# One-hot tables of a mixture-of-experts kernel turned by DMA instead of TensorE, and half of the top-k moved into the first expert round

### What does this kernel compute?

```python
# x: (64, 128, 128), ctx_1024: (64, 120, 128); 16 heads of 64; 8 experts, I = 512, CAPACITY = 2
def reference(x, ctx_1024, bias, Wq, Wk, Wv, Wp, gate_w, w_gate, w_up, w_down):
    x = x + cross_attention(layernorm(x), ctx_1024, ctx_1024, bias, Wq, Wk, Wv, Wp)
    x = x + ffn(layernorm(x), gate_w, w_gate, w_up, w_down)
    return x

def ffn(x, gate_w, w_gate, w_up, w_down):
    B, S, D = x.shape                              # 64, 128, 128
    E = gate_w.shape[0]                            # 8
    k = S // E * CAPACITY                          # 32 tokens of each expert and batch
    affinity = softmax(einsum('bsd,ed->bse', x, gate_w), axis=-1)
    gating, idx = top_k(affinity.transpose(0, 2, 1), k)
    x_in = x[arange(B)[:, None, None], idx]
    h = silu(einsum('bekd,eid->beki', x_in, w_gate)) * einsum('bekd,eid->beki', x_in, w_up)
    x_e = einsum('beki,edi->bekd', h, w_down)
    return zeros_like(x).at[arange(B)[:, None, None], idx].add(gating[..., None] * x_e)
```

### What does the change do?

The tables are turned by DMA transposes that SyncE issues (`turn` in the SP block), no longer by TensorE and a VectorE copy. In the rounds a table is written a step earlier, in odd steps, and its turned form goes to one of two buffers. Ahead of the rounds all four tables of round 0 are written one after the other (three of them straight into `back`, where the scatter uses them later), turned to four places in `x_in`, gathered into four banks, and copied to `x_in` by ScalarE and VectorE in turn. The top-k before the rounds covers rounds 0 and 1; that of rounds 2 and 3 (batches 32 to 63) is cut into 12 pieces that VectorE does between the hidden products of steps 0 to 3 of round 0, and its token numbers follow in step 4. Round 0 is written out step by step instead of in a loop. VectorE's first instruction of the routing waits for a zero fill by GpSimd.

```diff
@@ -63,7 +63,7 @@
         gate_sb = sb("gate_sb", [D, E], F32)
 
 
-        pick = sb("pick", [128, B // 4, 4, E // 4], F32)
+        pick = sb("pick", [128, B // 4 + 1, 4, E // 4], F32)
 
         gain = sb("gain", [128, B // 4, E], F32)
 
@@ -676,7 +676,7 @@
             slots(pe, lambda t, par: [step(t, par, g) for g in range(GROUPS)])
 
 
-def routing(nc, v, scratch, bk_aff, bk_idx):
+def routing(nc, v, scratch, kept, ahead, bk_aff, bk_idx, bk_later):
 
 
 
@@ -701,6 +701,7 @@
     top, total, share = part(B), part(B), part(B)
     shifted, weights = part(B, E), part(B, E)
     aff = part(R, 4, 4, E)
+    used[0] = kept
     affT = part(R, S)
     vals, idx_f, idx_g, vals_T = (part(R, CAP) for _ in range(4))
     idx = part(R, CAP).bitcast(U32)
@@ -708,6 +709,7 @@
     exp_ready, aff_ready, aff_written, chain = (sem(n) for n in (
         "exp_ready", "aff_ready", "aff_written", "routing_chain"))
     shifted_ready, regroup_ready = sem("shifted_ready"), sem("regroup_ready")
+    pick_padded = sem("pick_padded")
     idx_ready, idx_written = sem("idx_ready"), sem("idx_written")
     count = [0]
     flat = lambda a: a.rearrange("p a b -> p (a b)")
@@ -737,25 +739,44 @@
                                     in_values=affT[:, r, :], imm_value=-1.0).then_inc(chain, 1)
             count[0] += 1
 
+    def later_take(dve, piece):
+
+        k, what = divmod(piece, 3)
+        at = slice(8 * k, 8 * (k + 1))
+        dve.wait_ge(chain, count[0])
+        for r in range(ahead, R):
+            if what == 0:
+                m = nc.vector.max(vals[:, r, at], affT[:, r, :])
+            elif what == 1:
+                m = nc.vector.max_index(idx[:, r, at], vals[:, r, at], affT[:, r, :])
+            else:
+                m = nc.vector.match_replace(out=affT[:, r, :], in_to_replace=vals[:, r, at],
+                                            in_values=affT[:, r, :], imm_value=-1.0)
+            m.then_inc(chain, 1)
+        count[0] += R - ahead
+
     def regrouped(pe, call, first, end):
 
         pe.wait_ge(idx_ready, call)
-        nc.tensor.matmul(bk_idx[:, CAP * first:CAP * end], regroup.rearrange("p a b c d -> p (a b c d)"),
+        nc.tensor.matmul((bk_idx if call == 1 else bk_later)[:, CAP * first:CAP * end], regroup.rearrange("p a b c d -> p (a b c d)"),
                          flat(idx_f[:, first:end, :]), start=True, stop=True).then_inc(idx_written, 1)
 
-    def tokens(dve, call, first, end):
-
-        quads = slice(4 * first, 4 * end)
+    def gains(dve, first, end):
+
         dve.wait_ge(chain, count[0])
         nc.vector.tensor_copy(idx_f[:, first:end, :], idx[:, first:end, :]).then_inc(idx_ready, 1)
 
         done(dve, nc.vector.transpose(flat(vals_T[:, first:end, :]), flat(vals[:, first:end, :])))
-        done(dve, nc.vector.tensor_scalar(flat(gain[:, quads, :]), flat(vals_T[:, first:end, :]), 1.0 / WSCALE,
-                                          None, ALU.mult))
+        done(dve, nc.vector.tensor_scalar(flat(gain[:, 4 * first:4 * end, :]), flat(vals_T[:, first:end, :]),
+                                          1.0 / WSCALE, None, ALU.mult))
+
+    def tokens(dve, call, first, end):
+
         dve.wait_ge(idx_written, call)
-        done(dve, nc.vector.tensor_copy(flat(idx_g[:, first:end, :]), bk_idx[:, CAP * first:CAP * end]))
-
-        done(dve, nc.vector.transpose(pick[:, quads, :, :].rearrange("p a b c -> p (a b c)"),
+        done(dve, nc.vector.tensor_copy(flat(idx_g[:, first:end, :]),
+                                        (bk_idx if call == 1 else bk_later)[:, CAP * first:CAP * end]))
+
+        done(dve, nc.vector.transpose(pick[:, 4 * first:4 * end, :, :].rearrange("p a b c -> p (a b c)"),
                                       flat(idx_g[:, first:end, :])))
 
     with nc.Block() as block:
@@ -772,6 +793,7 @@
                 for c in range(E // 4):
                     g = nc.gpsimd.tensor_copy(regroup[:, :, j, :, c], columns[:, :, j, c, :].rearrange("p q g -> p g q"))
             g.then_inc(regroup_ready, 1)
+            nc.gpsimd.memset(pick[:, B // 4, :, :], 0.0).then_inc(pick_padded, 1)
 
         @block.tensor
         def _(pe):
@@ -781,10 +803,12 @@
                                         ident[:, :])
             m.then_inc(aff_written, 1)
             pe.wait_ge(regroup_ready, 1)
-            regrouped(pe, 1, 0, 1)
+            regrouped(pe, 1, 0, ahead)
 
         @block.vector
         def _(dve):
+            dve.wait_ge(pick_padded, 1)
+
             def over_experts(a):
                 return a.rearrange("p (a b) -> p a b", b=1).to_broadcast([S, B, E])
 
@@ -804,9 +828,10 @@
             dve.wait_ge(aff_written, 1)
             done(dve, nc.vector.tensor_copy(flat(affT), bk_aff))
             for k in range(CAP // 8):
-                take(dve, k, 0, 1)
-            tokens(dve, 1, 0, 1)
-    return take, regrouped, tokens
+                take(dve, k, 0, ahead)
+            gains(dve, 0, ahead)
+            tokens(dve, 1, 0, ahead)
+    return later_take, regrouped, gains, tokens
 
 
 def experts(nc, v):
@@ -840,24 +865,26 @@
         y_all = y_flat[:, :].rearrange("p (g q i m d) -> p g q i m d", g=E // 4, q=4, i=2, m=M)
 
         hot_t = sb("hot_t", [128, 4 * (E // 4), S], F16)
-        hot = sb("hot", [S, 4 * (E // 4), 128], F16)
-
-        hot_ahead = (hot, y_flat[:, -E * 128:].rearrange("p (a b) -> p a b", a=E))
+        hot = sb("hot", [S, 2, 4 * (E // 4), 128], F16)
+
+        hot_ahead = [x_in[:, 1, 0, 2 * m:2 * m + 2, :].rearrange("p a b -> p (a b)").rearrange("p (a b) -> p a b", a=E)
+                     for m in range(M)]
         back = sb("back", [128, M, 4 * (E // 4), S], F16)
         bk_g, bk_u = [bank("bk_g0"), bank("bk_g1")], [bank("bk_u0"), bank("bk_u1")]
         bk_y, bk_c, bk_x = bank("bk_y2"), bank("bk_c"), bank("bk_x2")
-        bk_h = bank("bk_h", F16)
-
-        bk_q = (bk_c[:, :], bk_c[:, :], bk_y[:, :], bk_h[:, :].bitcast(F32))
-
-        bk_ahead = (bk_x, bk_c, bk_y)
+        bk_h = bank("bk_h")
+
+        bk_q = (bk_c[:, :], bk_c[:, :], bk_y[:, :], bk_h[:, :])
+
+        bk_ahead = (bk_x, bk_c, bk_y, bk_h)
         bk_tail = (bk_c[:, :], bk_x[:, :], bk_g[0][:, :], bk_g[1][:, :])
         gate_written, up_written, down_written = sem("gate_written"), sem("up_written"), sem("down_written")
         silu_ready, hid_f_ready = sem("silu_ready"), sem("hid_f_ready")
         hid_hi_ready, hid_lo_ready = sem("hid_hi_ready"), sem("hid_lo_ready")
         y_f_ready, y_hi_ready, y_lo_ready = sem("y_f_ready"), sem("y_hi_ready"), sem("y_lo_ready")
-        hot_t_ready, hot_written, hot_ready = sem("hot_t_ready"), sem("hot_written"), sem("hot_ready")
-        gather_written, x_in_ready = sem("gather_written"), sem("x_in_ready")
+        hot_t_ready, hot_moved = sem("hot_t_ready"), sem("hot_moved")
+        ahead_moved = [sem(f"ahead_moved{m}") for m in range(M)]
+        gather_written, x_in_ready, x_in_odd_ready = sem("gather_written"), sem("x_in_ready"), sem("x_in_odd_ready")
         back_ready, scatter_written, out_ready = sem("back_ready"), sem("scatter_written"), sem("out_ready")
         y_moved, stored = sem("y_moved"), sem("stored")
         pick_ready = sem("pick_ready")
@@ -872,6 +899,10 @@
             def one(r, gather, scatter):
                 step(r, 0, 0, gather, False)
                 step(r, 1, 1, gather, scatter)
+                if isinstance(r, int) and r == 0:
+                    for e in range(2, E):
+                        step(r, e, e % 2, gather, False)
+                    return
                 with eng.Fori(2, E - 1, 2) as e:
                     step(r, e, 0, gather, False)
                     step(r, e + 1, 1, gather, False)
@@ -883,13 +914,20 @@
             if R > 1:
                 one(R - 1, False, True)
 
+        def alone(eng):
+
+            eng.nop(nofuse=True)
+
         def quad_of(e, odd):
 
             if isinstance(e, int):
                 return e // 2
             return (e - odd) // 2
 
-        take, regrouped, tokens = routing(nc, v, y_flat[:, :].bitcast(F32), bk_u[0][:, :], bk_u[1][:, :])
+        AHEAD = 2
+        TOKENS_STEP = 4
+        later_take, regrouped, gains, tokens = routing(
+            nc, v, y_flat[:, :].bitcast(F32), E * M * D // 2, AHEAD, bk_u[0][:, :], bk_u[1][:, :], bk_c[:, :])
         block = ctx.enter_context(nc.Block())
 
         @block.sync
@@ -901,6 +939,8 @@
                 if e == 0:
                     if some(M * r):
                         sp.wait_ge(scatter_written, M * r)
+                if isinstance(r, int) and r == 0 and e == TOKENS_STEP:
+                    sp.wait_ge(pick_ready, 1)
                 to = slice(CAP * (e % 4), CAP * (e % 4 + 1))
                 for q in range(4):
                     sp.dma_start(y_all[to, e // 4, q, :, :, :], y[CAP * q:CAP * (q + 1), :, :, :]).then_inc(y_moved, 16)
@@ -913,41 +953,51 @@
                 at = bass.ds(b, 4) if not isinstance(b, int) else slice(b, b + 4)
```

(135 more changed lines are left out.)

### Where does the old version spend its time?

How to read it: one execution, slowest core, us unless ns; L and a number is a source line. 1 busy time by engine, 2 the same in 40 slices (tenths; PEclk the granted TensorE clock), 3 DMA queues, 4 the chain that set the end, 5 groups by cost and what they waited for, 6 DMA issues and landing times. The chain is left out here.

```text
span 1080.4 us, 47391 instructions
## 1 busy us (share of the span) xinstructions
PE 1001.7 (93%) x13640; PEld 810.5 (75%) x13640; DVE 895.2 (83%) x3981; ACT 839.0 (78%) x2536; POOL 724.7 (67%) x1086
## 2 busy tenths in 40 slices
PE   4999999999999999999999999983799999999995
PEld 3777888888888888888888888872466666666664
DVE  4999999999999999999999999995756565665553
ACT  5888898888988898888889899881576666666562
POOL 6677677777767676776767676772077667677673
PEclk9999999999999999999999999995599999999998
DMA  3998887888888887888888888892001121111112
GB/s 102 167 149 158 164 169 153 163 166 163 162 163 163 164 168 153 167 164 165 160 162 166 165 165 156 172 162 45 1 21 29 31 69 29 47 48 32 50 49 69
DMA packets 440585, 130.91 MB, mean 121 GB/s; under 512 B 417504, under 2 KB 433888, under 8 KB 440544
## 3 DMA queue, kind: packets, MB, share of 16 engines
q1 hardware_dynamic: 439680, 128.24, 61.0%
q10 hardware_dynamic: 864, 2.16, 0.5%
HBM read 16.58 MB, written 4.19 MB: 19 GB/s over the span
## 5 line engine op out<-in xcount | busy, mean ns | idle before, releaser
L432 ACT ACTIVATE probs<-neg,negmax 128x120 f32<-128x120 f32 x1024 | 320.4, 387 | 76.6 <-DVE negmax L461 76.1
L461 DVE CUSTOM_DVE_ANT_0 neg<-bk_s,bias_sb 128x120 f32<-128x120 f32 x1024 | 226.2, 275 | 3.3 <-PE bk_s L593 2.2
L1136 POOL TENSOR_TENSOR hid<-hid_f,hid 128x512 f16<-128x512 f32 x128 | 167.7, 1314 | 74.4 <-ACT hid L1090 73.4
L288 POOL CAST parts<-probs 128x480 f16<-128x480 f32 x256 | 151.9, 593 | 95.2 <-ACT probs L432 95.2
L296 POOL TENSOR_TENSOR parts<-o_sb,parts 128x256 f16<-128x256 f32 x256 | 172.0, 672 | 48.8 <-ACT parts L397 48.8
L593 PE MATMUL bk_s<-qk 64*128 64x120 f32 x2048 | 181.4, 294 | 8.7 <-DVE negmax L461 4.2
L545 DVE TENSOR_TENSOR parts<-probs,parts 128x480 f16<-128x480 f32 x256 | 171.3, 669 | 0.0
L593 PEld LDWEIGHTS bk_s<-qk 64*128 64x128 f32 x2048 | 136.7, 186 | 32.6 <-issue 13.6
L1190 DVE TENSOR_TENSOR hid_f<-bk_u,silu 128x512 f32<-128x512 f32 x128 | 88.4, 691 | 85.7 <-ACT silu L1083 35.0
L389 ACT COPY qk<-bk_a 128x496 f32<-128x496 f32 x256 | 146.5, 572 | 2.3 <-PE bk_a L580 2.3
L311 POOL TENSOR_TENSOR rstd<-vpe,half 128x2 f32<-128x2 f32 x69 | 77.2, 1118 | 68.2 <-DVE vpe L512 68.2
(11 more groups left out here) (165 smaller groups left out, 3562.9 us busy)
## 6 DMA issues: line engine op xcount, KB each, us to landing
y_all<-y SPq DMA_DIRECT2D x128, 64.0 KB, 2.0
wst<-ffn_w SPq DMA_DIRECT2D x64, 96.0 KB, 2.6
w_f<-parts SPq DMA_TRANSPOSE x260, 3.7
x_sb<-x SPq DMA_DIRECT2D x64, 64.0 KB, 2.3
out<-x_sb SPq DMA_DIRECT2D x16, 256.0 KB, 2.0
ctx_f<-ctx_t SPq DMA_DIRECT2D x64, 60.0 KB, 2.0
w_f<-wqkv_t ACTq DMA_DIRECT2D x3, 512.0 KB, 5.4
wp_sb<-wp_t ACTq DMA_DIRECT2D x1, 512.0 KB, 5.9
```

The lines of the kernel that those rows point to most:

```text
L288: pool.tensor_copy(p_parts[g][:, 0, :, 0:K], probs[g % 2][:, :, :]).then_inc(p_hi_ready, 1)
L432: e = nc.scalar.activation(probs[g % 2][:, i, :], neg[g % 2][:, i, :], ACT.Exp, bias=negmax[g % 2][:, i:i + 1], scale=-1.0)
L461: r = nc.vector.tensor_tensor_reduce(out=neg[g % 2][:, i, :], in0=bk_s[i % 2][:, (i // 2) * K:(i // 2 + 1) * K], in1=bias_sb[:, :], scale= ...
L1136: nc.gpsimd.tensor_tensor(hid[1][par][:, ic, :], hid_f[ic % 2][:, :], hid[0][par][:, ic, :], ALU.subtract).then_inc(hid_lo_ready, 1)
```

### How fast was the old version?

| what | value |
|---|---|
| time, median of 3 runs | 1084.17 us (1082.05 to 1084.37) |
| the profiled execution: its own time / its span | 1082.19 us / 1080.4 us |
| busy over the span: PE, PEld, DVE, ACT, POOL | 93%, 75%, 83%, 78%, 67% |
| mean granted TensorE clock | 0.975 of full speed |
| last attention product / first expert projection | about 744 us / 775.5 us |
| w_f<-parts (the attention's DMA transposes), median from issue to landing | 3.7 us, 260 issues |

### Faster or slower?

| | before | after |
|---|---|---|
| time, median | 1084.16 us (1082.05 to 1084.37) | 1069.62 us (1069.33 to 1069.65) |
| span of the profiled execution | 1080.4 us | 1067.8 us |

A forecast was written before the change was run, and what follows sets the result against it. The prediction took TensorE to bound the expert rounds. From 1084.2 us it took 7.5 us for the transposes leaving TensorE and 1.5 us for the start, giving about 1075 us, range 1071 to 1082.

The forecast's parts named there:

- the start, sized at 1.5 us: First one-hot table to first projection, with the top-k and waits ahead: changes both ways, net about -1.5 us.
- TensorE bounds the rounds, so what leaves it is won: Expert rounds: taking 12 steps' one-hot transposes off TensorE shortens them almost one for one, counted as 7.5 us.
- took off 2.9 us for overlap: Expert rounds: of 10.4 us for twelve steps, the part only overlapping the next product's fill is not won, leaving 7.5 us.
- The DMA transposes stay hidden in the rounds: Expert rounds: DMA transposes issued some 8 us before the first gather needs them should stay hidden.
- the wait for GpSimd: Start: VectorE first waits for GpSimd's copies (1.71 us) and the zero fill, about +1.9 us.
- the wider top-k: Start: top-k of two rounds instead of one adds an estimated 1.8 us to 4.5 us.
- first table to first product: Start: four tables, DMA transposes and copies on two engines replace a 17.7 us chain by about 12.5 us.
- The deferred top-k goes into free time of VectorE: Round 0: top-k pieces of rounds 2 and 3 use VectorE time freed by three scatter tables; no size given.
- The way to 1086 us: Start and first steps: late transposes and top-k pieces delaying hidden products each give back some 5 us; slower given 0.06.

### Why was the prediction wrong?

The main cause of the 14.5 us is that TensorE, busy for 281.82 of the 284.95 us of the expert stage, lost the 12 turns of the one-hot tables and the hand-over around them: with these turns, and VectorE's copies behind them, put back in the changed kernel, it took 1078.74 us, 9.1 us more, and its expert stage was 8.49 us longer. The rest, about 5 us, lies in the start. The prediction had the direction and, for the rounds, the mechanism right. Its sum was too small (9 us), and its range ended at 1071 us, 1.4 us above the measured 1069.62 us. The step that failed is the start, sized at 1.5 us: with the turns put back, the rest of the change alone still gained 5.0 us on the kernel before, and beyond the first expert step its rounds were as long as before (269.24 against 269.39 us). In the profiles 2.9 us of the start's gain come before the first expert product, and 2.2 us in the first step.

- *TensorE bounds the rounds, so what leaves it is won: right, and sized at 7.5 us where 8.5 us came.* Scaled from nine turns in the trace before, twelve cost 10.4 us of work and idle time, and the prediction took off 2.9 us for overlap; 1.9 us would have been right, and no run shows which part overlaps. Eight transposes that nobody reads, put back in each of the 12 steps cost 4.5 us of the stage; the other 4 us are the hand-over, of which 3.05 us show as TensorE idle time (turns put back against transposes that nobody reads).
- *The DMA transposes stay hidden in the rounds: right but for the first.* Their median was 3.1 us from issue to landing. The prediction counted on an issue some 8 us ahead; the first table's DMA went out 3.1 us before its gather, whose weight load stood waiting for 0.6 us while earlier products ran for part of it. The profile shows no wait for the other eleven. The Trainium skill ("DMA: Bandwidth & Descriptors", Rules for kernel authors) says that a DMA issued early and waited for late overlaps its fixed cost; the trace agrees for those eleven, with the 3.1 us against steps of 7.8 to 9.1 us. The Trainium skill ("VectorE: DVE Perf Modes", Rules for kernel authors) prefers TensorE for a 128x128 transpose where PSUM will do as a destination; here the DMA, with tables written a step earlier, was better by 8.5 us, since TensorE was the bound and the DMA engines were busy for 0.15 of the stage in the kernel before.
- *The start, sized at -1.5 us: the step that failed.* Three terms of it were estimated and all came near: the wait for GpSimd +1.3 us (said +1.9), the wider top-k +1.4 us (said +1.8), first table to first product 12.06 us (said 12.5). Together they give -2.9 us. What the sum did not have at all is the clock: it took the rounds' first products as they stood before. Before, TensorE ran its gathers in groups with gaps, between tables, turns and VectorE copies, and the first ten products ran at 1.2 GHz (granted clock 0.50, 0.61 to 0.63 us each); with four tables turned in a row the 32 gather products come almost without a gap, the clock reaches 2.4 GHz while they run, and step 0 shrinks from 15.56 to 13.39 us. With filler products in the gaps of the old start, the turns still on TensorE, step 0 took 13.52 us in two profiles: the cause is the gaps. The Trainium skill ("TensorE: Matmul & The Clock Gate", Part 1) describes these two levels as set by how busy the engine was of late; this case's traces agree.
- *The deferred top-k goes into free time of VectorE: right, and worth more than was said.* Put back into the start it cost 7.4 us. In the profiles the first product came 4.4 us later and the clock fell to half again (step 0 +2.15 us), while steps 1 to 3 have the same lengths with and without it. Without this part the new start would end later than the old one (32.06 against 30.56 us from the routing's first GpSimd copy to the first product). The way to 1086 us that the prediction named, late transposes at the start and top-k pieces that delay the first steps, did not come about: the first product came 2.9 us earlier, and step 0 was shorter.
- *What stays open.* The clock's 2 us are measured in step 0 of profiles. With fillers in the old start, the median time was 0.4 and 1.2 us below before, ratios 0.9998 (0.9986 to 1.001) and 0.9993 (0.9982 to 1.0004), so a gain of the full 2 us was not shown in the times. Executions of one kernel differ by up to 5.4 us here, the attention's end moved by 4 us between profiles, and one scatter's wait for a DMA moved by 1.2 us; whether the clock rises as late in every execution of the kernel before was not measured. How the hand-over's 4 us divide between late tables, copies and semaphores was not measured either.

### What carries over to other kernels?

Where one engine is busy without a break, price what leaves it by its own busy time and by the hand-over around it, which here was worth nearly as much (4.0 beside 4.5 us). Look at the granted clock ahead of a stage as well as in it: here a start that did TensorE's work in one dense stretch handed the next stage a full clock. Work that is needed only much later can go behind the first product that everything waits for, into the engine's free time; here VectorE's deferred top-k cost nothing in steps 1 to 3.

### What did the runs show of the hardware?

A transpose of 128 x 1024 fp16 values by DMA landed 3.0 to 4.5 us after its issue in the rounds (median 3.1 us of twelve), and 3.2 to 3.3 us for the four in the start, issued one after the other.

Once granted, the full clock was kept through idle stretches of over a microsecond: with fillers in the old start TensorE was busy for only 2.79 of the 5 us from 770 to 775 us, with one idle stretch of 1.25 us, and the clock stood at 1.00 throughout. With the top-k put back into the new start it was lost: it was 1.00 up to 775.25 us and 0.50 from 775.50 us on, in an idle stretch of 1.77 us, with eight gather products before it and an idle stretch of 1.31 us before those. No run here shows where the line between the two lies. The plan of that run allowed for 3.4 us of delay and up to 2 us at half clock; it got 4.4 us and 2.15 us.
